# A language-model tower on one core: the loop over chunks written out as straight code

**Profile.** The page is one execution under the profiler, slowest core; times in us unless marked ns, Lnnn a source line. Parts: engine busy times, 40 slices in busy tenths (PEclk is TensorE's granted clock), DMA queues, the critical chain, the costliest instruction groups (busy, mean ns, idle before and its releaser), DMA issues.

```text
span 592.7 us, 20123 instructions
## 1 busy us (share of the span) xinstructions
PE 542.9 (92%) x7370; PEld 504.3 (85%) x7370; DVE 465.9 (79%) x1120; ACT 401.8 (68%) x1066; POOL 368.2 (62%) x552
## 2 busy tenths in 40 slices
PE   2579999999999988999799997999979999999973
PEld 2468999999999978999699997999979999999863
DVE  3668879888888886888878885789858889888873
ACT  3249787777877773777767785777747877777841
POOL 5467876667766773667756665666646676644330
PEclk9799999999999997999999998999989999999998
DMA  5000001110111011010111101011100111100011
GB/s 166 18 20 21 20 20 38 38 38 29 29 38 30 27 40 35 22 37 20 39 39 37 34 24 39 20 38 37 38 22 20 37 38 38 37 20 20 19 38 35
DMA packets 20989, 20.08 MB, mean 34 GB/s; under 512 B 8740, under 2 KB 18854, under 8 KB 20902
## 3 DMA queue, kind: packets, MB, share of 16 engines
q1 hardware_dynamic: 15782, 10.36, 5.7%
q0 software_dynamic: 5120, 8.43, 5.1%
HBM read 10.39 MB, written 8.39 MB: 32 GB/s over the span
## 4 chain that ended last, share of the span: by engine, by line
PE 74%; DVE 11%; issue 8%; ACT 4%; POOL 2%; DMA 1%; DVEq 1%; POOLq 0%; ACTq 0%
PE ps L774 27%; PE ps L763 20%; PE ps L861 10%; PE ps L880 10%; PE ps L752 7%; ACT v_diag L463 4%; DVE ln_raw L586 2%; DVE out_sb L685 2%; DVE ctx_lo L578 2%; DVE h L612 1%; POOL base L302 1%; DVE scores L636 1%; DMA dom_int<-domain_map,id_sb 1%; DVE ln_stat L591 0%; PE ps L798 0%
## 5 line engine op out<-in xcount | busy, mean ns | idle before, releaser
L463 ACT ACTIVATE v_diag<-ps 32x128 f32<-32x128 f32 x512 | 137.2, 268 | 5.6
L358 POOL TENSOR_TENSOR shifted<-scores,score_max 128x512 f32<-128x512 f32 x64 | 67.1, 1049 | 45.1 <-DVE score_max L642 43.7
L302 POOL DMA_INDIRECT base<-emb_table,id_sb x64 | 66.4, 1038 | 30.3 <-issue 27.7
L410 ACT ACTIVATE xn<-h,ln_shift,ln_rstd 128x256 f32<-128x256 f32 x128 | 69.8, 597 | 7.8 <-POOL ln_shift L333 4.8
L306 POOL DMA_INDIRECT dom_int<-domain_map,id_sb x64 | 60.7, 949 | 19.5 <-issue 19.5
L323 POOL TENSOR_TENSOR ln_var<-ln_stat,eps 128x2 f32<-128x2 f32 x64 | 13.2, 207 | 95.2 <-DVE ln_stat L591 94.3
L880 PE MATMUL ps<-v_diag,probs_t 128*32 128x68 f32 x2048 | 70.3, 304 | 0.0
L861 PE MATMUL ps<-k_slots,q_t 64*32 64x128 f32 x2048 | 69.0, 272 | 0.1
L880 PEld LDWEIGHTS ps<-v_diag,probs_t 128*32 128x32 f32 x2048 | 60.9, 126 | 4.7 <-issue 0.3
L861 PEld LDWEIGHTS ps<-k_slots,q_t 64*32 64x32 f32 x2048 | 51.9, 106 | 11.5 <-issue 7.3
L417 ACT ACTIVATE base_hi<-ps 128x512 fp32r<-128x512 f32 x32 | 19.2, 599 | 59.5 <-PE ps L752 59.5
(11 more groups left out here) (122 smaller groups left out, 1893.3 us busy)
## 6 DMA issues: line engine op xcount, KB each, us to landing
out<-out_sb SPq DMA_DIRECT2D x32, 256.0 KB, 2.2
base<-emb_table,id_sb POOLq DMA_INDIRECT x64
dom_int<-domain_map,id_sb POOLq DMA_INDIRECT x64, 2.3
id_sb<-ids SPq DMA_DIRECT2D x32, 1.0 KB, 1.8
w_exp_sb<-w_exp SPq DMA_DIRECT2D x1, 256.0 KB, 2.8
w_proj_sb<-w_proj SPq DMA_DIRECT2D x1, 256.0 KB, 3.0
wq_sb<-wq SPq DMA_DIRECT2D x1, 256.0 KB, 2.8
wk_sb<-wk SPq DMA_DIRECT2D x1, 256.0 KB, 3.3
```

Of the source, the lines that this page charges most:

```text
L302: pool.indirect_dma_start(base[c.par][:, t, :], None, emb_table, bass.IndirectOffsetOnAxis(id_sb[c.par][:, t:t + 1], 0))\
L358: pool.tensor_tensor(shifted[t][:, :, :], scores[t][:, :, :], score_max[t][:, :].unsqueeze(2).to_broadcast([128, 16, BLOCK]), ALU.subtract ...
L410: last = act.activation(dst[p][:, t, :], src[:, t, :], ACT.Identity, scale=L["rstd"][p][:, t:t + 1], bias=L["shift"][p][:, t:t + 1])
L463: last = act.activation(v_diag[c.par][32 * u:32 * u + 32, :, b, u, 0:D_HEAD, :], ps_v[32 * b:32 * b + 32, :, 64 * u:64 * u + 64] .rearrang ...
```

**Starting point.**

| | before |
|---|---|
| time, median of 3 runs (range) | 597.05 us (596.05 to 598.4) |
| span of the profiled execution, first to last instruction | 592.7 us |
| granted TensorE clock, mean | 0.979 |
| instructions | 20123 |
| busy: PE / PEld / DVE / ACT / POOL | 92% / 85% / 79% / 68% / 62% |
| chain that ended last: PE / DVE / issue / ACT | 74% / 11% / 8% / 4% |
| queue q8, instructions | 70 packets, 1.15 MB |
| queue q14, instructions | 17 packets, 0.14 MB |

**Task.**

```python
def tok(token_ids, domain_map, emb_table, W_exp, W_proj):      # 8 domains, 32 wide
    base = emb_table[token_ids]
    dom = domain_map[token_ids]
    out = base
    for d in range(n_domains):
        mask = (dom == d)[..., None].astype(base.dtype)
        expanded = jnp.einsum('bsd,ed->bse', base, W_exp[d])
        out = out + 0.1 * jnp.einsum('bse,de->bsd', expanded, W_proj[d]) * mask
    return out

def attn(x, ...):                                              # 16 heads of 16
    q, k, v = (split_heads(x @ W.T + b) for W, b in ((Wq, bq), (Wk, bk), (Wv, bv)))
    q = q / (math.sqrt(D_HEAD) * jnp.exp(beta)[None, :, None, None])
    # bias: 0 where query >= key, the distance is a multiple of 4 and under 512; else -inf
    p = softmax(jnp.einsum('bhsd,bhtd->bhst', q, k) + bias, axis=-1)
    return merge_heads(jnp.einsum('bhst,bhtd->bhsd', p, v)) @ Wo.T + bo

def ffn(x, Wg, bg, We, be):
    probs = softmax(x @ Wg + bg, axis=1)
    return (x @ We + be) * max(probs)

h = tok(x, ...)
h = h + attn(layernorm(h), ...)
h = h + ffn(layernorm(h), ...)
```

**Modification.** The hardware loop is gone: all 37 steps are built as straight code on every engine, with constant counts in the waits and constant addresses. The single semaphore increments that stood ahead of some instructions inside the loop (`stand_alone`) are gone too. The order of the work on every engine, the tiles and the buffers stay.

```diff
 class Chunk:
-    def __init__(self, offset, j=None):
-        self.par = offset % 2
-        self.quad = offset % 4
-        self.k = offset if j is None else 4 * j + offset
-        self.pair = offset // 2 if j is None else 2 * j + offset // 2
+    def __init__(self, k):
+        self.k = k
+        self.par = k % 2
+        self.quad = k % 4
+        self.pair = k // 2
 
-LOOP_FROM, LOOP_TO = 10, 30
-
-def run_steps(engine, step):
-    def peeled(n):
+def run_steps(step):
+    for n in range(N_CHUNK + LAST_LAG):
         step(lambda lag: Chunk(n - lag) if 0 <= n - lag < N_CHUNK else None)
 
-    for n in range(LOOP_FROM):
-        peeled(n)
-    with engine.Fori(0, (LOOP_TO - LOOP_FROM) // 4) as j:
-        for s in range(4):
-            step(lambda lag: Chunk(LOOP_FROM + s - lag, j))
-    for n in range(LOOP_TO, N_CHUNK + LAST_LAG):
-        peeled(n)
...
-        def stand_alone(engine, c):
-            if not isinstance(c.k, int):
-                engine.sem_inc(s_passed, 1)
...
-                stand_alone(pool, c)
...
-                stand_alone(pe, c)
...
-            run_steps(pe, step)
+            run_steps(step)
```

More of the change, by code:

```diff
@@ L37 @@
 class Chunk:
-    def __init__(self, offset, j=None):
-        self.par = offset % 2
-        self.quad = offset % 4
-        self.k = offset if j is None else 4 * j + offset
-        self.pair = offset // 2 if j is None else 2 * j + offset // 2
+    def __init__(self, k):
[3 more added lines that the diff above has]
+        self.pair = k // 2
 IDS_LAG, LAST_LAG = -2, 5
-LOOP_FROM, LOOP_TO = 10, 30
-def run_steps(engine, step):
-    def peeled(n):
+def run_steps(step):
+    for n in range(N_CHUNK + LAST_LAG):
         step(lambda lag: Chunk(n - lag) if 0 <= n - lag < N_CHUNK else None)
-    for n in range(LOOP_FROM):
-        peeled(n)
-    with engine.Fori(0, (LOOP_TO - LOOP_FROM) // 4) as j:
-        for s in range(4):
-            step(lambda lag: Chunk(LOOP_FROM + s - lag, j))
-    for n in range(LOOP_TO, N_CHUNK + LAST_LAG):
-        peeled(n)
 def is_first(c):
-    return isinstance(c.k, int) and c.k == 0
+    return c.k == 0
 def wait_past(engine, sem, count):
-    if not isinstance(count, int) or count > 0:
+    if count > 0:
         engine.wait_ge(sem, count)
 def at_most_all(count, per_chunk=1):
-    return min(count, per_chunk * N_CHUNK) if isinstance(count, int) else count
+    return min(count, per_chunk * N_CHUNK)
 def build_lm_tower(nc, ids, domain_map, emb_table, w_exp, w_proj, wq, wk, wv, wo, bo, wg, bg, we, be,
@@ L260, in load_ids @@
                 wait_past(sp, dom_in[c.par], 32 * c.pair)
-                stand_alone(sp, c)
                 sp.dma_start(id_sb[c.par][:, :], ids_by_chunk[c.k]).then_inc(ids_in[c.par], 16)
@@ L284, in step @@
                     sp.wait_ge(out_saved, 2 * c.k + 2)
-                    stand_alone(sp, c)
                     sp.dma_start(out_by_chunk[c.k], out_sb[c.par][:, :, :]).then_inc(out_stored[c.par], 16)
-            run_steps(sp, step)
+            run_steps(step)
             for p in range(2):
@@ L381, in step @@
                     layernorm_scalars(1, c)
-            run_steps(pool, step)
+            run_steps(step)
         @block.scalar
@@ L458, in save_v_diagonal @@
                 wait_past(act, ctx_done, c.k - 1)
-                if isinstance(c.k, int) and c.k < 2:
+                if c.k < 2:
                     act.wait_ge(v_diag_cleared, 2 * c.k + 2)
@@ L509, in step @@
                         round_weights(("wf",), (wf_sb,), s_setup_v, 10)
-            run_steps(act, step)
+            run_steps(step)
         @block.vector
@@ L588, in statistics @@
                 dve.wait_ge(ln_raw[w], c.k + 1)
-                stand_alone(dve, c)
                 for t in range(2):
@@ L742, in step @@
                         split_weights(("wf",), (wf_sb,), 6)
-            run_steps(dve, step)
+            run_steps(step)
         @block.tensor
```

**Effect.** Run time went down by 3.8%.

The straight kernel took 573.89 us (median of 4 runs, 570.4 to 575.19) and the kernel before 596.55 us beside it (594.1 to 598.4). The ratio is 0.9617, with a 95% interval of 0.9572 to 0.9662.

A forecast was written before the change was run, and what follows sets the result against it. TensorE was taken to bound the kernel where the change acts. 597.05 us less 24.7 us (13.4 stops, 7 clock, 4.3 steps) is 572.4 us; with 1.6 us left for moved stops, 574 us, between 568 and 584 us.

The forecast's parts named there:

- four stops of TensorE: Ahead of the first product of a step, TensorE stands still four times, 13.4 us in all, taken for the loop's jumps.
- The second term: After three of the jumps, TensorE's clock falls to 0.50 for an estimated 14 us, costing 7 us.
- The third term: In the loop's steps, register arithmetic, added increments and waits on registers cost 0.2 us a step, 4.3 us.
- The step that carried the sum: Between 150.51 and 518.34 us, 21 steps at the straight steps' 16.34 us would take 343.1 us, not 367.83 us.
- The 1.6 us left for stops that move elsewhere: Allowance of 1.6 us for stops moving elsewhere, added to 572.4 us to forecast 574 us.
- The rival: Over all 37 steps, straight code fetched late: nine stops of 5.8 us, 52 us, time near 629 us; slower 0.03.

**Why the prediction was right.**

The forecast was 574 us and 573.89 us were measured. The prediction priced the loop at 24.7 us by taking the straight steps of the same kernel, 16.34 us each, as what a step without a loop costs. It split the sum into three terms: four stops of TensorE, 13.4 us; the half clock behind them, 7 us; and 0.2 us a step, 4.3 us.

The main cause of the gain is TensorE's jump back over four steps of code. In the kernel before, four branches took 3.5 to 3.9 us each, and TensorE stood still for 13.4 us. With the loop left on TensorE alone and all other engines straight, the kernel took 592.75 us, against 573.89 us without any loop and 596.1 us for the kernel before beside it. With four jumps over three instructions put into the straight kernel it took 574.37 us. With TensorE's loop cut to two steps, nine jumps over some 980 instruction records in place of four over 1,957, it took 573.98 us in one run, and TensorE fetched 26 packets of code where straight code took 60 and the long loop 70. So it is code that lies too far back and is fetched anew. At each of the long jumps a packet of code starts about 1.0 us behind the start of the branch and takes 1.1 to 1.4 us; what fills the rest of the 3.5 to 3.9 us stays open. The Trainium skill, page "Runtime: NRT & Kernel Launch", section "Instruction fetch mechanics", says that a taken branch to a target outside the current window of two pages, of 256 instructions each, forces a fetch before the engine goes on. The trace agrees for the jump over 1,957 records. It does not for the jump over 980, which is farther than two such pages and took 0.2 us with no fetch; here the measurement decides.

The prediction took the four stops for the jumps from their number alone, four waits and four backward jumps; that was a guess then, and the branch records of the trace bear it out.

The second term was the clock: after a stop it fell to 0.50, and ten to twelve matmuls started in 2 us where twenty do at 1.00. The estimate of 14 us at half clock, costing 7 us, was measured as 13.7 us, costing 6.4 to 6.8 us. In the straight kernel TensorE was never idle in these steps and its clock never fell in them.

The third term, 0.2 us a step, was about right in size (4.3 us forecast, 4.8 us left of the 25.0 us by which the steps became shorter; counted directly, the 17 steps without a jump were 5.6 us longer), but its reason was left vague: register arithmetic, increments and waits in general. Whose they are matters. TensorE's own cost nothing: with the loop on it alone, steps without a jump took 16.21 to 16.34 us, as in straight code. VectorE's cost it: with the loop on VectorE alone the kernel took 579.2 us, and the output product waited for VectorE's tile ctx_lo, the low part of the context, in every one of 21 steps. In straight code that tile is ready 0.1 to 0.2 us before TensorE's first matmul on it. With VectorE's loop this matmul came 0.12 to 0.35 us later in most steps and over 0.5 us later in the step behind each of VectorE's jumps. The trace before showed this wait (16 weight loads held for 4.5 us in all), and it could have been named.

The step that carried the sum, taking the straight steps as the price of a step without a loop, held: 16.34 us were taken for each and 16.32 us were measured. The 1.6 us left for stops that move elsewhere had no such cause: no stop moved into these steps. That the total came within 0.1 us is in part luck. The steps became 25.0 us shorter, the median time only 22.7 us (from 596.55 to 573.89 us), where the prediction took 597.05 us less 23 us. In the two profiled executions the gap is that the first steps came 2.9 us later after, with 10.2 us at half clock in them against 6.8 us; these first steps varied by about 4 us among all the kernels traced, with and without loops. Whether this makes up the gap in the other executions too is not shown.

The rival, that longer straight code is fetched late and stops the engines more often, did not happen: TensorE fetched 60 packets in place of 70, and it was never idle in these steps.

**What to carry to other kernels.**

Most of this loop's cost lay in how far back TensorE had to jump: a jump over some 980 instruction records took 0.2 us and did not show in the time, one over 1,957 took 3.3 to 3.9 us, with a fall of the clock behind most. So before a whole program is written out, try a shorter body on the engine that stops. Where a kernel has the same steps in and out of a loop, the trace already holds the price of the change: compare the step's period in both places. And look at the engine that finishes its tile only 0.1 us ahead of the busy one: here an increment or a register operation on VectorE showed in nearly every step, while on TensorE, which had work queued, it did not.

**What the runs showed of the hardware that was not expected.**

- TensorE ran a loop body of some 980 records without fetching it again (26 packets for the whole program in place of 60). The same page and section of the Trainium skill calls the instruction memory a first-in first-out store with purely sequential prefetch, of 2,048 instructions on TensorE. The runs add that code passed once can be run again while it is held, and that a body of 1,957 records, under that size, was already fetched again.
- The three jumps that brought the clock down and the one that did not were alike in length: the second stop, 3.35 us long, was followed by no half clock in the kernel before, the third, of 3.14 us, was followed by 3.4 us of it. With the loop on TensorE alone the second was followed by 6.8 us and the fourth by none. So the length of the stop alone does not decide it.
- A taken short jump on TensorE took 207 to 240 ns, on the other engines 45 to 67 ns. In the straight kernel with short jumps put in, each with its pause cost 0.4 us of the step; in the loop of two steps nothing shows (16.34 us a step against 16.32 us).
